# A wait after every second gather: GpSimd's indirect DMAs in a graph attention kernel

**Profiler page.** The page is one execution under the profiler, slowest core; times in us unless marked ns, Lnnn a source line. Parts: engine busy times, 40 slices in busy tenths (PEclk is TensorE's granted clock), DMA queues, the critical chain, the costliest instruction groups (busy, mean ns, idle before and its releaser), DMA issues. The chain is left out here.

```text
span 3856.0 us, 57614 instructions
## 1 busy us (share of the span) xinstructions
PE 2929.0 (76%) x13477; PEld 2362.2 (61%) x13478; DVE 1936.5 (50%) x4962; ACT 755.6 (20%) x2073; POOL 2729.0 (71%) x2817
## 2 busy tenths in 40 slices
PE   1475665767676898798987999999999997800886
PEld 1353544545554666566665888888888886700664
DVE  8676667787876765643443112331313223112589
ACT  6200000001111111122222222222322322200341
POOL 6477777777777777777776777777777777774730
PEclk6687877878888998899998999999999998955988
DMA  9533333333333444344443222222222222110869
GB/s 350 171 103 102 105 107 109 110 109 113 111 114 115 120 122 123 116 127 127 128 130 89 63 59 57 71 54 71 71 57 68 57 68 62 42 25 21 285 220 386
DMA packets 289866, 437.42 MB, mean 113 GB/s; under 512 B 60488, under 2 KB 223539, under 8 KB 288563
## 3 DMA queue, kind: packets, MB, share of 16 engines
q0 software_dynamic: 114208, 216.64, 21.4%
q1 hardware_dynamic: 77503, 127.56, 9.1%
q10 hardware_dynamic: 98004, 91.50, 7.3%
HBM read 329.96 MB, written 105.97 MB: 113 GB/s over the span
## 5 line engine op out<-in xcount | busy, mean ns | idle before, releaser
L633 POOL DMA_INDIRECT rows<-feats,src_t x1500 | 1475.9, 984 | 483.5 <-issue 443.6
L1307 POOL DMA_INDIRECT got<-row_dram,src_sorted x1024 | 981.5, 959 | 335.0 <-issue 335.0
L792 PE MATMUL node_sums<-rows,hot 128*128 x3904 | 1001.1, 411 | 269.7 <-SPq L616 156.1
L792 PEld LDWEIGHTS node_sums<-rows,hot 128*128 128x128 f32 x3904 | 769.7, 204 | 468.4 <-issue 351.6
L1388 PE MATMUL d_hidden<-d_yt,w 128*128 128x256 f32 x2752 | 626.8, 381 | 26.6 <-DVE d_yt L1465 26.6
L1399 PE MATMUL d_expert<-w,hid 128*128 128x256 f32 x2752 | 621.9, 379 | 0.0
L851 DVE TENSOR_SCALAR hot<-iota,rel,ew_t 128x128 f32<-128x128 f32 x1952 | 558.3, 364 | 64.4 <-issue 0.7
L1388 PEld LDWEIGHTS d_hidden<-d_yt,w 128*128 128x128 f32 x2752 | 522.7, 191 | 97.5 <-issue 26.2
L1399 PEld LDWEIGHTS d_expert<-w,hid 128*128 128x128 f32 x2752 | 522.9, 190 | 71.1
L1450 DVE TENSOR_TENSOR yo<-d_expert,b2r 128x512 f32<-128x512 f32 x172 | 118.9, 691 | 891.1 <-PE d_expert L1399 883.4
L1334 ACT ACTIVATE hid<-d_hidden,b1c 128x256 f32<-128x256 f32 x688 | 287.5, 470 | 893.2 <-PE d_hidden L1388 857.8
(11 more groups left out here) (310 smaller groups left out, 2534.0 us busy)
## 6 DMA issues: line engine op xcount, KB each, us to landing
ys<-y_dram SPq DMA_DIRECT2D x49, 1024.0 KB, 9.0
y_dram<-yo ACTq DMA_DIRECT2D x172, 256.0 KB, 2.2
rows<-feats,src_t POOLq DMA_INDIRECT x1500, 2.8
got<-row_dram,src_sorted POOLq DMA_INDIRECT x1024
x_dram<-x ACTq DMA_DIRECT2D x98, 128.0 KB
xs<-x_dram SPq DMA_DIRECT2D x49, 256.0 KB, 9.8
x_ring<-in_x ACTq DMA_DIRECT2D x97, 128.0 KB
state_dram<-got SPq DMA_DIRECT2D x8, 1536.0 KB, 5.2
```

Source lines behind the costliest of these rows:

```text
L633: pool.indirect_dma_start(rows[:, g % RING, j, :], None, feats, bass.IndirectOffsetOnAxis(ap=m.src_t[:, g * GT + j:g * GT + j + 1], axis=0 ...
L792: t = pe.matmul(psA[:, ds(((code >> 1) & 1) * 512, FEAT)], hot[:, r, j, :], rows[:, ds((code >> 2) & (RING - 1), 1), j, :], start=False, s ...
L1307: pool.indirect_dma_start(got[:, k, j, 0:ROWF], None, m.row_dram, bass.IndirectOffsetOnAxis(ap=m.src_sorted[:, b * BLOCK + j:b * BLOCK + j ...
```

**Timings so far.**

| | before |
|---|---|
| time, median of 3 runs | 3860.28 us (3856.63 to 3863.17) |
| profiled execution | 3857.74 us, span 3856.0 us |
| TensorE busy | 2929.0 us (76%) |
| VectorE busy | 1936.5 us (50%) |
| ScalarE busy | 755.6 us (20%) |
| GpSimd busy | 2729.0 us (71%) |
| gathers of `got`, GpSimd L1307 | 1024, 981.5 us busy, 335.0 us of gaps before them |
| gathers of `ns`, GpSimd L1710 | 98, 103.3 us busy, 30.4 us of gaps before them |

**Reference program.**

```python
x = x + gnn(layernorm(x), src, dst, edge_weight)      # gather, weight, segment sum, matmul
y = layernorm(x)
h = (y @ W_gat).reshape(M, HEADS, NUM_EXPERTS)
a_src, a_dst = (h * att_src).sum(-1), (h * att_dst).sum(-1)
e = leaky_relu(a_src[src] + a_dst[dst])
ee = exp(e - segment_max(e, dst)[dst])
alpha = ee / (segment_sum(ee, dst)[dst] + 1e-16)
agg = segment_sum(h[src] * alpha[:, :, None], dst) + b_gat
scores = layernorm(agg, ln_gamma, ln_beta).reshape(M, HEADS, NUM_EXPERTS).mean(1)
topk_s, topk_i = top_k(scores, 2);  w = softmax(topk_s)
for ei in range(NUM_EXPERTS):
    g = where(topk_i == ei, w, 0.0).sum(-1)
    out += g[..., None] * (gelu(y @ W1[ei] + b1[ei]) @ W2[ei] + b2[ei])
x = x + out
```

**Patch.** GpSimd counts its gathers in both stages. Before every gather whose number is a positive multiple of `TOGETHER` = 2 it waits until all earlier ones have landed. The landings are counted on two semaphores in turn instead of one for each buffer (attention) or part (combine), and the waits of VectorE and SyncE follow these new counts.

```diff
+TOGETHER = 2
@@ attention_and_experts
-        s_got = [sem(f"d_gathered{k}") for k in range(NBUF)]
+        s_got = [sem(f"d_gathered{k}") for k in range(TOGETHER)]
@@ gpsimd
                 for j in range(BLOCK):
+                    n = b * BLOCK + j
+                    if n > 0 and n % TOGETHER == 0:
+                        for q in range(TOGETHER):
+                            pool.wait_ge(s_got[q], 16 * (n // TOGETHER))
                     pool.indirect_dma_start(got[:, k, j, 0:ROWF], None, m.row_dram,
                                             bass.IndirectOffsetOnAxis(
                                                 ap=m.src_sorted[:, b * BLOCK + j:b * BLOCK + j + 1], axis=0)
-                                            ).then_inc(s_got[k], 16)
+                                            ).then_inc(s_got[n % TOGETHER], 16)
@@ maxima
-                v.wait_ge(s_got[b % NBUF], 16 * BLOCK * (b // NBUF + 1))
+                for q in range(TOGETHER):
+                    v.wait_ge(s_got[q], 16 * (BLOCK // TOGETHER) * (b + 1))
@@ combine
-        s_got = [sem(f"f_gathered{n}") for n in range(PARTS)]
+        s_got = [sem(f"f_gathered{q}") for q in range(TOGETHER)]
@@ sync
                 if k == SLOTS // 2:
-                    sp.wait_ge(s_got[0], 16 * PART[1])
+                    for q in range(TOGETHER):
+                        sp.wait_ge(s_got[q], 16 * len(range(q, PART[1], TOGETHER)))
@@ gpsimd
                 for t in range(PART[part], PART[part + 1]):
+                    if t > 0 and t % TOGETHER == 0:
+                        for q in range(TOGETHER):
+                            pool.wait_ge(s_got[q], 16 * (t // TOGETHER))
                     pool.indirect_dma_start(ns[:, t, :], None, m.state_dram,
                                             bass.IndirectOffsetOnAxis(ap=m.last_pos[:, t:t + 1], axis=0),
-                                            bounds_check=GEDGES - 1, oob_is_err=False).then_inc(s_got[part], 16)
+                                            bounds_check=GEDGES - 1, oob_is_err=False).then_inc(s_got[t % TOGETHER], 16)
@@ gates
-                v.wait_ge(s_got[part], 16 * (b - a))
+                for q in range(TOGETHER):
+                    v.wait_ge(s_got[q], 16 * len(range(q, b, TOGETHER)))
```

**Effect.** Change in run time: +27.9%.

The changed kernel takes 4937.11 us (median of 8 runs, 4932.72 to 4942.51) against 3860.29 us: a ratio of 1.279, with a 95% interval of 1.2776 to 1.2804. That is 1077 us more, where 780 were forecast. The profiled executions have spans of 4938.2 and 3856.0 us.

A forecast was written before the change was run, and what follows sets the result against it. The prediction took the attention to be bound by GpSimd's gathers, with a serial tail behind the last one. It summed 3860 + 705 (attention) + 75 (last stage) = 4640 us, 8 times in 10 between 4520 and 4790 us.

The forecast's parts named there:

- the bound and the path: Attention: GpSimd's gathers bound it, a later last gather moves the end one for one, experts hide none; +705 us.
- The rival: Gathers: a landing comes before GpSimd could issue again anyway, so waits cost nothing; 3860 us, chance within 0.2% 0.01.
- the landing: Attention, second gather of a pair: about 2.3 us from its issue to its landing; each 0.1 us is 51 us.
- GpSimd's restart: Attention, after each pair's landing: GpSimd takes 0.35 us to begin its next gather.
- stalls and collisions with stores: Attention: 0.05 us added to each pair for expert stores on the same DMA engines, within 3.95 us a pair.
- the last stage: Combine, 98 gathers: 49 pairs at about 4.7 us take 230 us, ending near 3802 on the old scale; +75 us.

**Why the prediction was wrong: right in its direction and path, 297 us short.**

**The main cause.** GpSimd no longer keeps gathers in flight: after every second gather it stands still until the landing, and the attention ends with its last gather. The gaps ahead of its gathers there grew from 335.0 to 1294.9 us while its busy time stayed (981.5 and 981.8 us). With the last gather the stage behind it moved by 962 of the 1077 us. That it is the standing still and not the wait was shown by a window of four gathers in flight, in which 1020 gathers each wait for the gather four back: 3850.12 us, not slower than the kernel before.

**Right: the bound and the path.** The forecast said that the attention ends with GpSimd's gathers and that the experts on TensorE hide none of the delay, since VectorE already waited 178.8 us for gathered rows. After the change it waited 1154.4 us, for all eight blocks. With the waits in the attention alone the last gather moved by 983.9 us and the span grew by 987.3: one for one. The rival, that a landing comes before GpSimd could issue again anyway, is out: a gather's landing releases VectorE 2.40 us after the gather's start, against a spacing of 1.286 us before.

**Right: the landing.** The forecast took about 2.3 us from a gather's start to its landing. The page of the profile after gives a median of 2.3 us for these gathers from issue to landing (its last number):

```profile
got<-row_dram,src_sorted POOLq DMA_INDIRECT x1024, 2.3
```

The Trainium skill, in "DMA: Bandwidth & Descriptors", section "Anatomy of one DMA — SWDGE (gpsimd) path", gives about 2.0 us as the fixed cost of such a transfer, most of it the receipt of the write. The trace is a little above that.

**Wrong: GpSimd's restart, taken as 0.35 us.** This is the step that failed. From the second gather of a pair to the next pair the forecast had 2.30 us to the landing and 0.35 us to begin again; the trace has 2.31 and 0.74, together 3.05 (medians). That is 0.40 us more for each of 511 pairs, some 200 of the 297 us. The 0.35 us came from a DMA instruction that carries its own wait. In the changed kernel the wait on two semaphores is built as an instruction of its own, with the late landing, and a gather that waits for the early one. With the two waits written in the other order, and every instruction still there, the landing stayed at 2.31 us, the restart fell to 0.26, the interval to 2.57 us and the kernel to 4684.06 us: the order of two waits is worth 253 of the 1077 us. With one semaphore for both landings the restart is 0.26 us too, the interval 2.63 us in the median, and the kernel took 4718.59 us. So the forecast priced the wait as if the gather itself held it. With the other order the last attention gather lies 708.6 us behind that of the kernel before (4235.7 against 3527.1), where the forecast had 705; that they agree so closely is partly luck, since the restart is 0.09 us shorter than forecast there and the stalls of a pair 0.09 us longer.

The Trainium skill bears on both halves. "Perfetto Trace Analysis", section "Identifying Dependency Chains", says that an instruction that waits on several engines may get separate semaphore instructions ahead of it; here, where both semaphores tell of GpSimd's own gathers, the trace has 559 more wait instructions on GpSimd, one for each wait on two semaphores. The section "DMA Instruction — SWDGE (GPSIMD)" of the same page of the Trainium skill shows such a DMA decoded and put into a wait queue before its semaphores are met. The shorter restart of a gather that carries the late wait agrees with that: it would have its decoding behind it when the landing comes. The runs show the difference of 0.48 us (3.05 against 2.57), not what fills it.

**Too small: stalls and collisions with stores, taken as 0.05 us for a pair.** The mean period of a pair was 4.45 us against 4.30 for a quiet pair, so 0.15 us, which is some 50 more of the 297. What fills it was not tried apart.

**Too small: the last stage, taken as +75 us.** From the last attention gather to the end it grew by 120 us, 45 more than forecast, and with the waits taken out of that stage alone it was 117 us shorter. The forecast had 4.7 us for a pair there; 48 pairs took (4803.1 - 4534.2 - 1.3) / 48 = 5.6. The restart there is 0.82 us after the landing, again more than 0.35, and the landings are longer. The chain of work that ended last (start us, us, what) shows why:

```profile
4621.64 5.77 DMA ns<-state_dram,last_pos
4629.73 5.89 DMA ns<-state_dram,last_pos
4637.81 6.20 DMA ns<-state_dram,last_pos
4646.13 5.46 DMA ns<-state_dram,last_pos
...
4743.69 2.11 DMA ns<-state_dram,last_pos
4747.92 2.11 DMA ns<-state_dram,last_pos
4752.15 2.11 DMA ns<-state_dram,last_pos
```

In stretches a landing takes 5 to 6 us, and 2.1 us later. The forecast read 3.2 us from the one landing that was waited for before. The long landings fall in the stretches in which SyncE's transfers are under way, 28 loads of 1024 KB among them. One such stretch and one without them (from and to in us, length, busy times of the engines, TensorE's granted clock, the busy share of the DMA engines and GB/s):

```profile
4628.00:4660.00 32.00, 18.94 (x81) 14.28 (x79) 21.44 (x49) 4.18 (x8) 8.83 (x9) 0.83 0.98 364
4734.00:4805.00 71.00, 0.00 (x0) 0.00 (x0) 0.00 (x0) 0.00 (x0) 33.82 (x34) 0.50 0.01 0
```

In all 31 landings of over 4 us SyncE's queue filled at least half of the DMA engines' time while they were under way, in all 64 of under 3 us at most 0.23 of it. That the loads are the cause was not tried by a run without them.

**What stays open.** Before the gathers of the last stage one semaphore or two made almost no difference (266.6 against 268.9 us for all). There, by the traces, the late wait stands on an instruction ahead of the gather in either case, a wait instruction with two semaphores and a register move with one, and the restart is 0.82 and 0.76 us. That fits; a gather that carries the late wait there was not tried. With the waits in the attention alone, the attention ended 22 us later than with the waits in both stages: the landings were longer there, and why is open.

**What to carry to other kernels.**

Price a new wait by the landing plus the restart of the engine that waits, read from an instruction built in the same way: a wait that rides on the next gather restarted GpSimd 2.57 us after the last gather's start, and a wait in an instruction ahead of it 3.05 us. Where an engine has to wait for several semaphores, see which of them ends up on the instruction itself and give it the one that comes last, or count all landings on one, where the wait is for everything issued so far. Better, let a window of transfers stay in flight: a wait for the gather four back cost nothing, where a full stop after every second gather cost 28% of the kernel.

**What the runs showed of the hardware that was not expected.**

- From a landing to GpSimd's next gather it took 0.74 us when the wait stood in an instruction ahead of the gather, and 0.26 us when the gather carried it (medians of 511 pairs). GpSimd began 0.65 us later than VectorE after the same kind of landing (3.05 against 2.40 us from the gather's start) when its wait stood ahead of the gather, and 0.17 us later (2.57) when the gather carried it.
- A wait that a gather carries and that is already met cost nothing that can be seen: with 1020 of them the gathers were spaced by 1.25 us as before, and the kernel was 0.3% faster than without. The gain lies in fewer us of gaps ahead of the gathers (323.0 against 335.0); its cause was not sought.
